# A factorised pair-interaction network on one core: eight embedding fields of the first 128 samples looked up by one-hot matmuls

## What was changed

The fields are put in a new order, so that couples 0, 1, 4 and 5 hold the eight fields whose tables have 1000 rows. In the first stage (samples 0 to 127) these four couples are no longer gathered. Their tables are loaded whole (125 partitions of 8 rows each), VectorE compares the ids with the row numbers to make one-hot tiles (125 x 8 x 128 for each field), and TensorE multiplies the eight slices of each table with them and accumulates into the PSUM bank, which gives the transposed embeddings directly. The first bundles alternate between two banks, `tps` and `zacc`. ScalarE makes the quarters from the PSUM bank rather than from `xs`, right behind each bundle's copy. Matmuls of the identity stand ahead of some of the first bundles (`CLOCK_KEPT`: 8, 12 and 2 ahead of the third, fourth and fifth bundle). The ring of quarters grows from 4 to 8 groups, the ring of products shrinks from 40 to 36 tiles, and transposes, sums and folds are placed anew: 30 steps are folded by VectorE (36 before) and 27 by POOL (28 before).

```diff
-RING = 40 * COLS
+RING = 36 * COLS
 W_RING = 8
 W_FIRST = 3
 ROWS_RING = 32
 XS_RING = 32
-Q_RING = 4
+Q_RING = 8
 SPECIALS = 3
 MLP_GROUPS = 7
 
+
+LOOKED_UP = (0, 1, 4, 5)
+SMALL = (0, 1, 2, 7, 19, 22, 24, 28)
+OTHERS = [f for f in range(FIELDS) if f not in SMALL]
+ORDER = [*SMALL[:4], *OTHERS[:4], *SMALL[4:], *OTHERS[4:]]
+K_ROWS, K_TILES = 125, 8
+
 STAGES = ((0, 128), (128, 128), (256, 256), (512, 256), (768, 256))
 
 
 BUNDLES = (
-    ((0, 0, 2), (0, 2, 2), (1, 4, 2), (4, 6, 2), (7, 8, 2), (10, 10, 2), (15, 12, 2), (22, 14, 2)),
-    ((-3, 0, 4), (0, 4, 4), (3, 8, 4), (11, 12, 4)),
-    ((-14, 0, 2), (-4, 2, 2), (-2, 4, 2), (0, 6, 2), (4, 8, 2), (7, 10, 2), (12, 12, 2), (19, 14, 2)),
-    ((-9, 0, 2), (-6, 2, 2), (-3, 4, 2), (-1, 6, 2), (3, 8, 2), (9, 10, 2), (15, 12, 2), (19, 14, 2)),
-    ((-9, 0, 2), (-7, 2, 2), (-6, 4, 2), (0, 6, 2), (1, 8, 2), (7, 10, 2), (10, 12, 2), (16, 14, 2)),
+    ((0, 0, 2), (0, 2, 2), (0, 4, 2), (1, 6, 2), (6, 8, 2), (11, 10, 2), (13, 12, 2), (19, 14, 2)),
+    ((-2, 0, 4), (1, 4, 4), (5, 8, 4), (12, 12, 4)),
+    ((-14, 0, 2), (-9, 2, 2), (-1, 4, 2), (2, 6, 2), (6, 8, 2), (10, 10, 2), (13, 12, 2), (19, 14, 2)),
+    ((-9, 0, 2), (-5, 2, 2), (-2, 4, 2), (0, 6, 2), (3, 8, 2), (9, 10, 2), (13, 12, 2), (15, 14, 2)),
+    ((-8, 0, 2), (-6, 2, 2), (-4, 4, 2), (-1, 6, 2), (0, 8, 2), (2, 10, 2), (7, 12, 2), (12, 14, 2)),
 )
 
...
-    ((20, 14), (25, 20), (32, 30), (38, 31)),
-    ((12, 9), (23, 22), (30, 30), (31, 31)),
-    ((4, 3), (6, 6), (8, 7), (10, 10), (12, 11), (16, 15), (18, 16), (20, 19), (23, 21), (26, 24), (29, 26),
-     (31, 29), (33, 31)),
-    ((8, 8), (12, 11), (15, 14), (19, 16), (21, 18), (26, 24), (33, 29), (35, 31)),
-    ((8, 1), (11, 8), (13, 10), (17, 12), (19, 16), (22, 21), (24, 22), (25, 23), (27, 24), (29, 25), (32, 28),
-     (34, 31)),
+    ((17, 11), (22, 15), (26, 16), (30, 25), (31, 27), (32, 31)),
+    ((13, 8), (20, 12), (21, 16), (25, 24), (30, 29), (32, 31)),
+    ((3, 2), (5, 4), (7, 6), (9, 8), (11, 10), (13, 11), (16, 16), (20, 18), (23, 20), (26, 24), (31, 29), (33, 31)),
+    ((8, 8), (17, 13), (19, 16), (22, 19), (26, 24), (30, 27), (33, 28), (35, 30), (37, 31)),
+    ((8, 8), (10, 9), (13, 11), (15, 12), (17, 15), (19, 16), (21, 18), (23, 20), (26, 22), (28, 24), (32, 29),
+     (33, 30), (37, 31)),
 )
 
 FOLDS_AT = (
-    {1: (0,), 2: (2,), 4: (4,), 7: (7,), 10: (9,), 21: (19,), 25: (24,), 27: (27,), 30: (29,)},
-    {3: (2,), 12: (10,), 14: (13,)},
-    {3: (1,), 16: (15, 16), 19: (18,), 23: (21,), 25: (23,), 29: (28,)},
-    {1: (0,), 3: (3,), 4: (2,), 5: (4, 5), 7: (7,), 10: (9,), 12: (12,), 14: (14,), 17: (15,), 18: (16, 17),
-     19: (18,), 21: (20,), 25: (23, 25), 28: (28,)},
+    {2: (0,), 15: (15,), 25: (23,)},
+    {12: (11,), 17: (15, 17), 18: (18,), 25: (24,), 30: (29,)},
+    {19: (18,), 25: (23, 24)},
+    {0: (0,), 2: (2,), 3: (3,), 5: (4,), 9: (8, 9), 16: (14,), 17: (15,), 18: (17,), 19: (16, 18), 20: (19,),
+     21: (21,), 25: (23,), 26: (26,), 27: (25,), 29: (28,), 30: (29,)},
     {},
 )
 FOLDED = [[k for of in plan.values() for k in of] for plan in FOLDS_AT]
 
 POOL_FOLDED = (
-    0, 1, 2, 3, 4, 5, 7, 8, 9, 10, 11, 12, 13, 14, 15, 16, 17, 18, 19, 20, 21, 23, 24, 25, 26, 27, 28, 29
+    0, 1, 2, 3, 4, 5, 7, 8, 9, 10, 11, 12, 13, 14, 16, 17, 18, 19, 20, 21, 23, 24, 25, 26, 27, 28, 29
 )
 
-SWAPPED_AT = {6: 2, 22: 18, 30: 27}
-
-QUARTERS_EARLY = 6
-
...
+def looked_up(b):
+    _, s, first, _ = ALL_BUNDLES[b]
+    return s == 0 and first in LOOKED_UP
+
+
+
+BUNDLES_BEFORE_SUMS = sum(at <= SUMS_AT[0][0][0] for at, _, _, _ in ALL_BUNDLES)
+
+
+def groups_in(bundles):
+
+    return sum(n // 2 - (j == 0) for _, _, j, n in ALL_BUNDLES[:bundles])
 
 
...
+        numbers = sb("numbers", [P, K_TILES])
+
+        some_ids = wt2[:, :, :].bitcast(i32).rearrange("p a b -> p (a b)")
+
+        def table_at(n):
+            return zs[0:K_ROWS, n // 2, n % 2 * COLS:(n % 2 + 1) * COLS]
+
+        def one_hots(c):
+            at = RING - (len(LOOKED_UP) - c) * 2 * K_TILES * P
+            return prod[0:K_ROWS, at:at + 2 * K_TILES * P].rearrange("p (f t c) -> p f t c", t=K_TILES, c=P)
+
...
+        def bank_of(b):
+
+            return zacc if b < BUNDLES_BEFORE_SUMS and b % 2 else tps
 
...
             sp.dma_start(idx[:, 0:2 * COUPLES], ids[:, 0:2 * COUPLES]).then_inc(first_ids_loaded, 16)
-            load_weights(0)
+            sp.dma_start(numbers[:], row_numbers).then_inc(numbers_loaded, 16)
             sp.dma_start(ident[:], eye).then_inc(consts_loaded, 16)
             sp.dma_start(window[:], ones).then_inc(consts_loaded, 16)
             sp.dma_start(window4[:], ones4).then_inc(consts_loaded, 16)
+            for n in range(len(LOOKED_UP) // 2):
+                if n:
+
+                    sp.wait_ge(tables_loaded[2 * n - 1], 2 * 16)
+                sp.dma_start(some_ids[:, n * COLS:(n + 1) * COLS],
+                             small_ids[:, n * COLS:(n + 1) * COLS].to_broadcast([P, COLS])
+                             ).then_inc(some_ids_loaded[n], 16)
+            if len(LOOKED_UP) == 2:
+                sp.wait_ge(tables_loaded[1], 2 * 16)
+            load_weights(0)
             sp.dma_start(idx[:, 2 * COUPLES:], ids[:, 2 * COUPLES:]).then_inc(ids_loaded, 16)
...
+                if looked_up(b):
+                    continue
...
+            for c, j in enumerate(LOOKED_UP):
+                if c == 2:
+
+                    act.wait_ge(tables_loaded[1], 2 * 16)
+                for f in range(2):
+                    act.dma_start(table_at(2 * c + f), tables[2 * j + f].rearrange("(p t) e -> p (t e)", t=K_TILES)
+                                  ).then_inc(tables_loaded[c], 16)
+
             def copy_bundle(b):
+                tps = bank_of(b)
                 _, s, first, couples = ALL_BUNDLES[b]
                 cols, slot = STAGES[s][1], x_slot(s, first)
                 act.wait_ge(transposed, b + 1)
                     act.wait_ge(drained, units_before((COUPLES * s + first - XS_RING) // COUPLES + 1))
                 of = tps[:, 0:couples * cols].rearrange("p (n c) -> p n c", c=cols)
                 nc.scalar.activation(xs[:, slot:slot + couples, 0:cols], of, ACT.Copy).then_inc(x_ready, 1)
-
-            def copy_quarters(s, g):
+                for j in range(first, first + couples, 2):
+                    if j:
+                        copy_quarters(s, j // 2, tps[:, (j - first) * cols:(j - first + 2) * cols])
+
+            def copy_quarters(s, g, of):
                 number, cols = (GROUPS - 1) * s + g - 1, STAGES[s][1]
-                act.wait_ge(x_ready, bundles_with(s, 2 * g + 1))
                 if number >= Q_RING:
 
-                    past, of = divmod(number - Q_RING, GROUPS - 1)
-                    act.wait_ge(drained, units_before(past, steps_of_group(of + 1)[-1] + 1))
+                    past, before = divmod(number - Q_RING, GROUPS - 1)
+                    act.wait_ge(drained, units_before(past, steps_of_group(before + 1)[-1] + 1))
                 for n in range(PARTNERS):
-                    f = n % 2
                     for part in range(2):
-                        of = EMBED * f + PART * part
+                        at = EMBED * (n % 2) + PART * part
                         done = nc.scalar.activation(quarters[PART * n:PART * (n + 1), number % Q_RING, part, 0:cols],
-                                                    xs[of:of + PART, x_slot(s, 2 * g + n // 2), 0:cols], ACT.Copy)
+                                                    of[at:at + PART, n // 2 * cols:(n // 2 + 1) * cols], ACT.Copy)
                 done.then_inc(quarters_copied, 1)
 
...
-                    for t, g in quarters_at(s, k):
-                        copy_quarters(t, g)
...
+            def one_hots_of_couple(c):
+                dve.wait_ge(some_ids_loaded[c // 2], 16)
+                for f in range(2):
+                    n = 2 * c + f
+                    nc.vector.tensor_tensor(
+                        one_hots(c)[:, f, :, :],
+                        some_ids[0:K_ROWS, n * P:(n + 1) * P].rearrange("p (o c) -> p o c", o=1).to_broadcast(
+                            [K_ROWS, K_TILES, P]),
+                        numbers[0:K_ROWS, :].rearrange("p (t o) -> p t o", o=1).to_broadcast([K_ROWS, K_TILES, P]),
+                        ALU.is_equal).then_inc(one_hot, 1)
+
...
+            dve.wait_ge(numbers_loaded, 16)
+            for c in range(len(LOOKED_UP)):
+                one_hots_of_couple(c)
...
             def bank_is_free(bundles, groups):
 
+                if bundles < BUNDLES_BEFORE_SUMS:
+                    bundles = max(0, bundles - 1)
                 pe.wait_ge(x_ready, bundles)
+                pe.wait_ge(quarters_copied, groups_in(bundles))
                 if groups:
                     pe.wait_ge(relu_done, groups)
 
+            def keep_clock(bank, matmuls):
+
+                pe.wait_ge(consts_loaded, 3 * 16)
+                for n in range(matmuls):
```

(51 more changed lines are left out.)

## What the kernel has to compute

```python
e = jnp.stack([tbl_0[ids[:, 0]], ..., tbl_31[ids[:, 31]]], axis=1)      # 1024 x 32 x 64
p, q = e[:, ids_x, :], e[:, ids_y, :]                                   # the 496 pairs i < j
z = jnp.einsum('bpj,bpj->bp', jnp.einsum('bpi,pij->bpj', p, w), q)      # w: 496 x 64 x 64
h = jnp.concatenate([z, dense_ctx], axis=1)                             # 512 wide
h = jnp.maximum(h @ W_top1 + b_top1, 0.0)                               # 512
h = jnp.maximum(h @ W_top2 + b_top2, 0.0)                               # 256
y = h @ W_top3                                                          # 1
```

## Baseline

| | |
|---|---|
| time before, median of 3 | 436.79 us (435.48 to 436.89) |
| the profiled execution's own time | 439.1 us |
| its span in the profile | 437.3 us |
| TensorE (PE) busy | 401.8 us, 92% |
| VectorE (DVE) busy | 326.9 us, 75% |
| GpSimd (POOL) busy | 313.1 us, 72% |
| ScalarE (ACT) busy | 139.5 us, 32% |
| share of TensorE in the chain that ended last | 86% |

### Its profile

How to read it: one execution, slowest core, us unless ns; L and a number is a source line. 1 busy time by engine, 2 the same in 40 slices (tenths; PEclk the granted TensorE clock), 3 DMA queues, 4 the chain that set the end, 5 groups by cost and what they waited for, 6 DMA issues and landing times.

```text
span 437.3 us, 11320 instructions
## 1 busy us (share of the span) xinstructions
PE 401.8 (92%) x4680; PEld 291.6 (67%) x4680; DVE 326.9 (75%) x361; ACT 139.5 (32%) x346; POOL 313.1 (72%) x288
## 2 busy tenths in 40 slices
PE   0477999799987999999999999999999999999997
PEld 0366888788876676677766666655766777776542
DVE  0177948397672977999989978986999898989500
ACT  1453225463055332130553130341527060300021
POOL 5777777777777777777777777777775778969500
PEclk9996999899998999999999999999999999999999
DMA  7248666485564683564565343462554543451000
GB/s 226 55 119 269 185 213 205 124 253 175 163 181 148 177 284 109 146 167 127 131 183 175 76 100 98 134 159 76 141 134 121 148 119 84 129 168 33 1 0 0
DMA packets 44950, 60.52 MB, mean 138 GB/s; under 512 B 10082, under 2 KB 20578, under 8 KB 44772
## 3 DMA queue, kind: packets, MB, share of 16 engines
q1 hardware_dynamic: 36708, 51.41, 39.3%
q0 software_dynamic: 8192, 8.40, 9.5%
HBM read 51.38 MB, written 0.00 MB: 118 GB/s over the span
## 4 chain that ended last, share of the span: by engine, by line
PE 86%; ACT 4%; issue 4%; DVE 2%; POOL 2%; DMA 1%; DVEq 0%
PE pbuf L525 51%; PE zacc L552 20%; PE tps L507 4%; PE tps L559 3%; PE pbuf L559 3%; ACT quarters L388 3%; PE tps L565 2%; PE pbuf L565 2%; POOL rows L355 2%; DVE prod L449 1%; PE tps L571 1%; DVE prod L464 1%; DMA rows<-tbl_d,idx 1%; ACT zs L394 0%; DVE prod L473 0%
## 5 line engine op out<-in xcount | busy, mean ns | idle before, releaser
L449 DVE TENSOR_TENSOR prod<-pbuf,quarters 128x1024 f32<-128x1024 f32 x224 | 259.9, 1215 | 80.4 <-PE pbuf L525 55.6
L355 POOL DMA_INDIRECT rows<-tbl_d,idx x256 | 247.3, 966 | 80.1 <-issue 77.7
L525 PE MATMUL pbuf<-xs,weights 64*128 64x256 f32 (+1 forms) x2480 | 248.2, 349 | 5.2 <-DVE prod L449 3.9
L525 PEld LDWEIGHTS pbuf<-xs,weights 64*128 64x128 f32 x2480 | 202.4, 193 | 47.8 <-issue 30.5
L388 ACT ACTIVATE quarters<-xs 32x256 f32<-32x256 f32 (+1 forms) x280 | 104.0, 371 | 3.9
L552 PE MATMUL zacc<-prod,window 128*32 128x256 f32 (+1 forms) x1968 | 94.6, 339 | 8.3 <-ACT zs L394 8.2
L552 PEld LDWEIGHTS zacc<-prod,window 128*32 128x32 f32 x1968 | 57.3, 112 | 40.0 <-issue 14.7
L362 POOL TENSOR_TENSOR prod<-prod 128x1024 f32<-128x1024 f32 x28 | 65.5, 2370 | 17.2 <-DVE prod L449 17.1
L375 ACT ACTIVATE xs<-tps 128x512 f32<-128x512 f32 (+1 forms) x36 | 19.8, 551 | 153.0 <-PE tps L507 152.9
L507 PE MATMUL tps<-ident,rows 128*128 128x128 f32 x128 | 22.8, 297 | 19.1 <-DMA rows<-tbl_d,idx 13.5
L473 DVE TENSOR_TENSOR prod<-prod 128x512 f32<-128x512 f32 (+1 forms) x72 | 39.8, 597 | 0.3
(11 more groups left out here) (14 smaller groups left out, 24.6 us busy)
## 6 DMA issues: line engine op xcount, KB each, us to landing
weights<-wtiles_d SPq DMA_DIRECT2D x155, 256.0 KB
special<-xs SPq DMA_DIRECT2D x96, 64.0 KB
rows<-tbl_d,idx POOLq DMA_INDIRECT x256, 2.8
special<-xs SPq DMA_DIRECT2D x64, 32.0 KB
wt<-wtop_d SPq DMA_DIRECT2D x1, 1024.0 KB
dense<-dense_d SPq DMA_DIRECT2D x1, 512.0 KB, 5.4
wt<-wtop_d SPq DMA_DIRECT2D x1, 512.0 KB
idx<-ids_d SPq DMA_DIRECT2D x1, 112.0 KB, 2.4
```

Of the source, the lines that this page charges most:

```text
L355: pool.indirect_dma_start(rows[:, c % ROWS_RING, f * EMBED:(f + 1) * EMBED], None, tables[2 * j + f], bass.IndirectOffsetOnAxis(ap=idx[:, ...
L449: done = nc.vector.tensor_tensor(to, of, q, ALU.mult)
L525: done = nc.tensor.matmul(to[:, n, :], weights[a:a + EMBED, b % W_RING, duo * P:(duo + 1) * P], xs[a:a + EMBED, x_slot(s, i // 2), 0:cols] ...
```

## Forecast, written ahead of the run

TensorE was taken to bound the kernel, idle for long only in the first 60 us. Idle time 5.7 plus clock 3, less folds 2.7 and identity matmuls 2.2, gains 3.8 us: 433 us forecast, range 427 to 439.

## Timing with the edit

New time over old: 1.0359, so slower.

The changed kernel took 451.41 us (median of 4 runs, 450.25 to 453.35) beside 436.84 us for the kernel before in the same session (435.48 to 438.4). The ratio is 1.0359, with a 95% interval of 1.0323 to 1.0394: slower by 3.6%, where 433 us had been forecast.

The account below looks back on a forecast made before the run.

Parts of the forecast that it names:

- the first products at 19 us: Start of step 0: one-hot tiles at 1.15 us a field and later ids put the products 4.2 us later than before.
- a way to the other side: Column halves unpaired or whole tables late: look-ups 18 us, products from 26 us, about 440 us; slower by over 0.3%: 0.20.
- The look-ups' own cost: TensorE's 128 new matmul instructions in the first stage: about 9 us if the column halves pair.
- The idle time to be won: TensorE's 9.9 us idle from 15 to 60 us nearly all goes; less the 4.2 us later start, 5.7 us gained.
- a full clock: Granted clock, which fell to 0.50 around 39 us behind the waiting: staying full gives back about 3 us.
- The gathers: First stage: 8 of 32 gathers go, at 1.25 us each, so later groups of fields arrive 10 us earlier.
- Seven folds fewer: Seven more sum rounds on TensorE, three at 0.25 us and four at about 0.5 us: 2.7 us lost.
- The identity matmuls: The twelve ahead of the fourth bundle cost 2.2 us, as its gathers will have landed.
- The sum: Whole kernel: 5.7 + 3 - 2.7 - 2.2 = 3.8 us gained.

## Looking back

### Why the prediction was wrong

**The main cause.** The prediction had the first products at 19 us and the time at 433 us. They started at 36.2 us. The look-ups need whole tables, and each table was one load of 125 partitions, which ran on five of the sixteen DMA engines: the table queue shows five packets a load beside its 125 rows, and 29.1% of sixteen engines' time while the first tables were in flight. The last four tables took 18.5 us to land, and their look-ups stand ahead of the first products in TensorE's order. With each load cut into 112 and 13 partitions and nothing else changed, the first products started at 24.2 us and the kernel took 437.8 us (ratio 1.0039, 1.0002 to 1.0076) in place of 451.4 us (1.0359, 1.0323 to 1.0394). That is 13.6 us, or 3.2 of the 3.6 per cent. The start accounts for 12.0 us of it.

**The step that failed: "the first products at 19 us".** I costed the look-ups by VectorE's one-hot tiles and TensorE's matmuls, and took the tables' arrival as early, without a term. The shape of the transfer set its width: the table queue's 1040 packets are 1000 rows and five more a load, and its 1.3% of sixteen engines' span (93.5 us) is 0.09 us a packet. Over five engines that is 18.7 us for the eight tables, over sixteen 5.8 us. The prediction also named a rival, a way to the other side, that had late tables in it, but with first products at 26 us and a time of 440 us; it was too mild by 11 us.

**Sharing made up about half of the lateness, but only beside narrow loads.** Eight of SyncE's weight loads were issued before the last four tables landed, and from 20 to 25 us all sixteen engines were busy (DMA share 1.01). With all but the first of them held back until the tables were in, the last four tables took 12.8 us in place of 18.5 us, the first products started at 30.4 us, and the kernel took 444.4 us (ratio 1.0202). With the table loads split and the weights not held back the start was at 24.2 us, so splitting the loads alone brought the start forward by 12.0 us, and holding the weights back alone by 5.8 us.

**The look-ups' own cost: about right.** I had estimated 9 us. With the split loads they took 10.2 us. Of these the second 64 instructions took 3.7 us, 0.058 us each, where an identity matmul with as many columns took 0.12 us: the two column halves do run in pairs. The first 64, TensorE's first work in the kernel, took 6.5 us although the page shows a granted clock of 1.00 there too; no run shows why. In the changed kernel the look-ups took 12.3 us, part of them at the lower clock.

**The idle time to be won: right in size.** Before, TensorE was idle for 9.9 us between 15 and 60 us. With the split loads it is idle for 2.0 us there. The clock stays at 1.00 up to 60 us, and 888 product instructions of the first 120 us took 59.9 us where 880 took 63.1 us before, in line with the 3 us that the prediction gave to a full clock. From 60 to 120 us the clock is no better than before (0.94 against 0.97), so it is not shown that this term lasts to the end. In the changed kernel 8.7 us of idle time are still there between 15 and 60 us, and a good part of the busy time in it is look-ups at the lower clock and identity matmuls in place of products.

**The gathers: too much was expected.** The prediction had the later groups of fields arrive 10 us earlier, for eight gathers fewer. The last gather of the first stage started at 41.7 us before, at 37.7 us in the changed kernel and at 36.8 us with the split loads, 4.0 and 4.9 us earlier. The first gather started later (4.68 and 3.80 us against 2.83 us), and four gathers beside the one-hot comparisons took about 1.97 us each in place of 0.94 us. TensorE did not wait for them even so.

**Seven folds fewer: smaller than forecast.** The prediction charged 2.7 us. The busy time of the sum matmuls before, in the changed kernel and with the split loads:

```profile
L552 PE MATMUL zacc<-prod,window 128*32 128x256 f32 (+1 forms) x1968 | 94.6, 339 | 8.3 <-ACT zs L394 8.2
```

```profile
L646 PE MATMUL zacc<-prod,window 128*32 128x256 f32 (+1 forms) x2024 | 97.2, 339 | 2.5 <-issue 1.5
```

```profile
L648 PE MATMUL zacc<-prod,window 128*32 128x256 f32 (+1 forms) x2024 | 95.2, 334 | 1.6 <-ACT zs L450 1.0
```

The count of 56 more instructions is as forecast. The time rose by 2.6 us in the changed kernel and by 0.6 us with the split loads; over all five experiments it lay between 94.9 and 95.8 us.

**The identity matmuls: size nearly right, worth not settled.** I charged the twelve ahead of the fourth bundle with 2.2 us as a loss; with split loads they take 2.9 us, and all 22 take 5.7 us. Taking them away showed no gain: 452.0 us without them in the changed kernel, and 438.9 us against 437.8 us with the split loads, whose intervals overlap (1.0047 to 1.0124 and 1.0002 to 1.0076). In the first pair TensorE waited 2.1 us without them for a weight load that SyncE issues behind twelve small copies, where it waited 0.4 us with them. In the second pair the granted clock fell to 0.50 around 37 us without them and stayed at 1.00 with them, but TensorE also waited 3.1 us there for the copies and weights that SyncE issues. Whether the clock or that wait took back what was won is not separated.

**The sum.** It made the kernel 3.8 us faster with a start at 19 us. The split loads gave a start 5.2 us later, so by the same sum they make it 1.4 us slower. Measured were 437.8 us against 435.2 us for the kernel before in that session; by the ratio of 1.0039 that is 1.7 us slower (0.1 to 3.3 us). That agreement is partly luck, since the charges for the folds and for the identity matmuls were not borne out. What the run does show is that even with early tables the change gains nothing. TensorE's idle time falls from 35.5 us to 25.1 us, but its busy time rises from 401.8 us to 411.6 us: the look-ups (10.2 us) and the identity matmuls (5.7 us) take more than the products (248.2 to 243.6 us) and the transposes (22.8 to 21.1 us) give back. By 120 us it had done 888 product and 712 sum instructions, where the kernel before had done 880 and 749.

**What stays open.** With no field looked up and all else kept, the kernel took 439.1 us (1.0041 to 1.0111), so the rest of the change costs about 0.8% on its own. Which part of it (the identity matmuls, 8.0 us of TensorE in that run, the new order of transposes and sums, the longer hold on the bank, fewer folds) was not separated. Nor was the third bundle, the look-ups of the last four fields, moved back behind step 0, which does not need them; what that would save is not known. Whether early look-ups beat gathers at all is not settled by intervals that overlap.

### What to carry to other kernels

Count the engines that a load will use from its outer dimension before costing it by bytes. Here eight loads of 125 partitions moved 2 MB at the pace of five engines, and cutting each into 112 + 13 partitions brought the first products 12 us forward. The DMA share of 0.3 beside an engine that waited for a transfer was here the sign of a narrow load, not of bandwidth to spare. Look at what stands ahead of the first work in a fixed instruction order, too: step 0 waited for tables that it does not use. An unchanged idle total does not mean that waits are unchanged: here 19.1 us of waiting ahead of transposes went, and 21.4 us of waiting for one-hot tiles and tables came.

### What the runs showed of the hardware

- The narrow loads and the wide ones beside them held each other up. The same four tables landed after 18.5 us with eight weight loads issued before they were in, and after 12.8 us with one. The wide load of the first ids landed at 11.0 us beside tables of 125 partitions (issued at 3.3 us) and at 8.8 us beside split ones (issued at 3.1 us).
- Matmuls put in only to be busy were neither a clear gain nor a clear loss in two pairs of runs (451.4 and 452.0 us, 437.8 and 438.9 us), though they took 5.7 us of TensorE. Without them the clock was at 0.50 for longer (25 to 35 us, and around 37 us in the second pair), and in the second pair the time won at the start went to that and to a wait for SyncE's copies and weights.
- SyncE needs about 0.60 us to issue each of the small copies from `xs` to `special`. Twelve of them took 7.6 us, long enough to become the next wait when the first products came earlier; in the changed kernel they took 8.9 us, and TensorE waited for the weight load behind them, 0.4 us with the identity matmuls and 2.1 us without.
- Gathers issued by GpSimd took 0.94 us each, but three or four in each run with one-hot tiles took 1.8 to 2.0 us, all of them beside VectorE's one-hot comparisons. With no field looked up none took over 1.5 us.
